# A layer pair with a selective scan: last chunk's step sizes, copies of the row windows, and plain transposes

## The edit

Five things are altered. The last chunk's step sizes are finished by VectorE at step 11 of batches 1 to 4, one operation for each of the two parts in each batch; ScalarE's exponentials and logarithms for them go to steps 3 and 7 of batch 1, and ScalarE waits for the result ahead of batch 6. The copy to `xcur` goes; SyncE copies six windows of 44 tokens of each batch into `xw`, for batches 0 and 1 ahead of the fills with zeros, later two batches ahead. `turn` makes one transpose of 128 columns out of each two products with the identity, six in place of twelve. In the prologue, batch 0's turns come one place later, its `pro2` and `pro_b` later still, the counts of ties earlier, and ScalarE loads the table of Exp by a one-element instruction; two products of 512 columns with the identity stand ahead of the batches. The loads of the first two experts' weights go behind the broadcast of batch 5. Two buffers, `ekt` and `xsT`, share memory with `dga`.

```diff
@@ -109,7 +109,7 @@
         yg = xnf[:, 1536:2048].rearrange("p (j l) -> p j l", j=2)
         t1 = hb[:, 0:512].rearrange("p (h l) -> p h l", h=NH2)
         bands = [xnTw[:, :], hb[:, 1936:1936 + 4 * GW]]
-        xcur = sb("xcur", [P, NH2, XW])
+        xw = sb("xw", [P, 2, NH2, WN, 2, 64])
         bcur = sb("bcur", [BG, XW])
         ccur = sb("ccur", [BG, L])
         NCOL = cols.shape[1]
@@ -123,7 +123,7 @@
         dga = sb("dga", [P, 1024])
         brep = sb("brep", [P, P])
         brow = sb("brow", [P, P])
-        ekt = sb("ekt", [P, SLOTT * E1])
+        ekt = dga[:, 0:SLOTT * E1]
         blank = sb("blank", [P, ROW1])
         ident = sb("ident", [P, P])
         cfs = sb("cfs", [P, 129 + 128 + 128 + 128 + 1])
@@ -224,7 +224,7 @@
         w2f = w2b[:, :, :, :].rearrange("p a c d -> p (a c d)")
         xs = xnT[:, 0:8 * ROW1].rearrange("p (k r) -> p k r", k=8)
         ys = w1f[:, 4 * P:8 * P].rearrange("p (k d) -> p k d", k=4)
-        xsT = sb("xsT", [P, 2, P])
+        xsT = dga[:, SLOTT * E1:SLOTT * E1 + 2 * P].rearrange("p (a d) -> p a d", a=2)
         w1s = xm[:, 0, 0:2 * HID].rearrange("p (a h) -> p a h", a=2)
         b1t = sb("b1t", [P, E1, HC])
         b1s = sb("b1s", [P, 2, HC])
@@ -270,7 +270,7 @@
         names = ("waits_past "
                  "rows_at0 rows_at1 rows_at2 rows_at3 ld_i ld_s sum_ready norm_ready norm_root shift_ready norm2_ready ld_c ld_cv ld_w ld_late pe_done dve_done wconv_ready act_link dve_link pool_link "
                  "ps_ready ps_free psd_ready psd_free ab_ready scanned dw_ready c_out c_in00 c_in01 c_in10 c_in11 z_pool z_dve y_done "
-                 "bw_done bd_in0 bd_in1 xcur_ready rest_ready sp_ps sp_free pro_x pro_xe pro_bt pro_bte bd_ready ld_p brow_ps brow_sb bias_in dg_ready "
+                 "bw_done bd_in0 bd_in1 xw_in rest_ready sp_ps sp_free pro_x pro_xe pro_bt pro_bte bd_ready ld_p brow_ps brow_sb bias_in dg_ready "
                  "cb_ready m_ready t1_ready yg_ready dn_ready dn_evac "
                  "u_ready h_ready d_ready w1_in0 w1_in1 w2_in0 w2_in1 w_mid b2_in layer0 rows_x gates_ready rows_g moe_zero hot_ready cp_ready id_ready "
                  "xg_in0 xg_in1 xg_in2 xg_in3 xg_in4 xg_in5 xg_in6 xg_in7 xg_ps xg_sb ye_ready added0 added1 rows_in0 rows_in1 row_sum "
@@ -575,13 +575,14 @@
                         finish(b - 1)
                     if s - 1 in own_steps(b):
                         mult(b, par, s - 1, last)
-                    if b == 0 and s < 12:
+                    if b == 0 and s < 4:
                         dve.wait_ge(S["dve_link"], link.n)
-                        if s < 4:
-                            add_log(2 + s)
-                        elif s >= 8:
-                            last_steps(s - 8)
-                        dve_at["steps" if s > 3 else "logs"] = link.n
+                        add_log(2 + s)
+                        dve_at["logs"] = link.n
+                    if 0 < b < 5 and s == 11:
+                        dve.wait_ge(S["dve_link"], link.n)
+                        last_steps(b - 1)
+                        dve_at["steps"] = link.n
                     if s == 2:
                         correction(b)
                     if s == 3 and FIRST_E < b <= FIRST_E + AHEAD:
@@ -926,7 +927,22 @@
 
             sp.wait_ge(S["norm2_ready"], 4)
             sp.dma_start(rows.rearrange("(p t) r -> p t r", p=P)[:, :, 0:P], xn[:, :, :]).then_inc(S["rows_x"], 16)
-            sp.wait_ge(S["pool_link"], 3)
+            def windows(b):
+
+                if b > 0:
+                    sp.wait_ge(S["xw_in"], b * 96)
+                of = xm[:, :, b * L:(b + 1) * L]
+                to = xw[:, b % 2, :, :, :, :]
+                for q in range(WN):
+                    for j in range(2):
+                        first = int(q + j == 0)
+                        at = STARTS[q] + P * j - 1
+                        sp.dma_start(to[:, :, q, j, first:WK], of[:, :, at + first:at + WK]).then_inc(S["xw_in"], 16)
+
+            sp.wait_ge(S["pool_link"], 4)
+            sp.wait_ge(S["psd_free"], 4 + 2)
+            for b in range(2):
+                windows(b)
             for e in range(E0):
                 sp.dma_start(moe[e].rearrange("(p k) d -> p k d", p=P), blank[:, None, 0:P].broadcast_to([P, NT, P])
                              ).then_inc(S["moe_zero"], 16)
@@ -976,17 +992,19 @@
                             sp.wait_ge(S["z_dve"], by_dve(b - 2, 8 * k + 7))
                     sp.dma_start(cbc[par][:, 2048 * k:2048 * (k + 1)], crows[par, 2048 * k:2048 * (k + 1)].partition_broadcast(P)
                                  ).then_inc(S[f"c_in{par}{k}"], 16)
+                if b + 2 < NB:
+                    windows(b + 2)
 
             c_spread(0)
             sp.wait_ge(S["gates_ready"], 1)
             sp.dma_start(rows.rearrange("(p t) r -> p t r", p=P)[:, :, P:ROW], gts[:, :, :]).then_inc(S["rows_g"], 16)
 
-            c_spread(1)
-            sp.wait_ge(S["dve_link"], dve_at["steps"])
-            for e in range(2):
-                weights(e)
-            for b in range(2, NB):
+            for b in range(1, NB):
                 c_spread(b)
+                if b == 5:
+                    sp.wait_ge(S["dve_link"], dve_at["steps"])
+                    for e in range(2):
+                        weights(e)
             sp.wait_ge(S["z_pool"], by_pool(6, 15))
             sp.wait_ge(S["ab_ready"], 7 * 16)
             sp.dma_start(b2r, b2_0.rearrange("e d -> (e d)").partition_broadcast(P).rearrange("p (e d) -> p e d", e=E0)
@@ -1125,15 +1143,12 @@
 
                 for h in range(NH2):
                     o = M0[:, q * DI + h * P:q * DI + (h + 1) * P] if q < 2 else M1[:, h * P:(h + 1) * P]
-                    for j in range(2):
-                        at = STARTS[q] + P * j
-                        m = pe.matmul(o[64 * j:64 * j + 64, :], xcur[:, h, at:at + 64], ident[:, :], start=True, stop=True,
-                                      skip_group_check=True)
+                    m = pe.transpose(o, xw[:, b % 2, h, q, :, :].rearrange("p j c -> p (j c)"), ident[:, :])
                 return m
 
             def pro1a(b):
 
-                pe.wait_ge(S["xcur_ready"], b + 1)
+                pe.wait_ge(S["xw_in"], (b + 1) * 96)
                 if b > 0:
                     pe.wait_ge(S["dn_evac"], b)
                 if b > 0:
@@ -1151,7 +1166,7 @@
                     pe.wait_ge(S["ld_p"], 13 * 16)
                     pe.wait_ge(S["pool_link"], 6)
                 for h in range(NH2):
-                    pe.matmul(M1[:, L:2 * L], wbc[:, h, :], xcur[:, h, 1:1 + L], start=(h == 0), stop=(h == NH2 - 1),
+                    pe.matmul(M1[:, L:2 * L], wbc[:, h, :], xm[:, h, b * L:(b + 1) * L], start=(h == 0), stop=(h == NH2 - 1),
                               skip_group_check=True)
                 turn(b, 2).then_inc(S["pro_x"], 1)
 
@@ -1340,10 +1355,10 @@
                 opening(g)
                 if g in COUNT_AT:
                     count(COUNT_AT.index(g))
-                if g == 52:
+                if g == 50:
                     count_ties(0)
                     count_ties(1)
-                if g == 55:
+                if g == 52:
                     count_ties(2)
 
             def widen(j):
@@ -1368,14 +1383,12 @@
                         m = pe.matmul(bank[q][:, :], wup2[:, h * P:(h + 1) * P],
                                       z2p[:, 2 * j:2 * j + 2, K - 1:K - 1 + L], start=True, stop=True)
                     m.then_inc(S["psd_ready"], 1)
-                    if j == NC - 1 and q == 0:
+                    if j == NC - 1 and q == 1:
                         pe.wait_ge(S["rows_x"], 16)
                         pe.wait_ge(S["sum_ready"], 1)
                         pe.wait_ge(S["sp_free"], 6)
                         pro1a(0)
                         pro1b(0)
-                    if j == NC - 1 and q == 1:
-                        pro2(0)
 
             def steps(j):
 
@@ -1394,6 +1407,8 @@
                         m = pe.matmul(o[:, :], wll[:, kh, h * P:(h + 1) * P], xm[:, kh, j * CH:(j + 1) * CH],
                                       start=(kh == 0), stop=(kh == NH2 - 1))
                     m.then_inc(S["sp_ps"], 1)
+                    if j == NC - 1 and h == 0:
+                        pro2(0)
 
             for j in range(NC):
                 widen(j)
@@ -1410,6 +1425,8 @@
             pro3(0)
             pe.wait_ge(S["dg_ready"], 2)
             pe.wait_ge(S["dve_link"], dve_at["place"])
+            for _ in range(2):
+                pe.matmul(bank[5][:, :], ident[:, :], ident[:, None, :].broadcast_to([P, 4, P]), start=True, stop=True)
             for b in range(NB):
                 main(b, b % 2, b < NB - 1)
             for m in range(2):
@@ -1746,16 +1763,6 @@
             link(nc.scalar.activation(invat[:, :], invat[:, :], ACT.Copy, scale=-1.0))
             link(nc.scalar.activation(nega[:, :, :], nega[:, :, :], ACT.Copy, scale=-1.0))
 
-            def rows_now(b):
```

(37 more changed lines are left out.)

## The computation

```python
Xn = layernorm(layernorm(x))                       # (8, 256, 128)
X_main = silu(causal_conv(Xn @ W_up1.T) + conv_b)  # 256 channels, 4 taps
pp = X_main @ W_ll.T + b_ll
delta = softplus(pp[..., :256])                    # the step sizes
Bm, Cm = pp[..., 256:272], pp[..., 272:]
A = -exp(A_log)
A_bar = exp(delta[..., None] * A)
B_bar = (A_bar - 1) / (delta * A) * delta * Bm
H_t = A_bar_t * H_(t-1) + X_main_t * B_bar_t       # over the 256 tokens of a batch
Y = sum_n(C_t * H_t) * silu(Xn @ W_up2.T)
x = x + Xn_in + Y @ W_down.T + b_down + experts(Xn)  # 8 experts, each takes its 512 best tokens
# then the second layer: retention and 16 experts, 2 for each token
```

## Baseline

| | before |
|---|---|
| time, median of 3 runs | 564.65 us (562.9 to 569.03) |
| the profiled execution's own time | 563.26 us |
| its span | 561.4 us |
| TensorE busy | 501.7 us (89%) |
| VectorE busy | 405.5 us (72%) |
| GpSimd busy | 366.9 us (65%) |
| ScalarE busy | 326.6 us (58%) |
| chain that ended last | PE 72%, DVE 14%, DMA 4%, issue 4%, ACT 3% |

### Profiler output for the unedited kernel

How to read it: one execution, slowest core, us unless ns; L and a number is a source line. 1 busy time by engine, 2 the same in 40 slices (tenths; PEclk the granted TensorE clock), 3 DMA queues, 4 the chain that set the end, 5 groups by cost and what they waited for, 6 DMA issues and landing times.

```text
span 561.4 us, 14195 instructions
## 1 busy us (share of the span) xinstructions
PE 501.7 (89%) x4743; PEld 359.5 (64%) x4744; DVE 405.5 (72%) x1007; ACT 326.6 (58%) x794; POOL 366.9 (65%) x333
## 2 busy tenths in 40 slices
PE   2999987869999999999899999896799899999980
PEld 0733445546667676666566776453567899999970
DVE  6456649898989999999982345588676766666664
ACT  2687679757898988987234335056755444444420
POOL 3278685778799999999786777602667145455550
PEclk9999996879999999999999999997999899999995
DMA  7899923070642615527526546797111222222107
GB/s 222 141 181 346 295 90 90 8 289 5 218 137 94 229 20 219 148 100 245 170 58 178 175 151 204 214 369 259 44 47 55 53 52 57 61 60 54 50 10 224
DMA packets 70639, 78.93 MB, mean 141 GB/s; under 512 B 18225, under 2 KB 56232, under 8 KB 67642
## 3 DMA queue, kind: packets, MB, share of 16 engines
q1 hardware_dynamic: 63850, 65.28, 37.4%
q0 software_dynamic: 5392, 11.76, 8.5%
q10 hardware_dynamic: 1344, 1.18, 0.7%
HBM read 56.65 MB, written 22.59 MB: 141 GB/s over the span
## 4 chain that ended last, share of the span: by engine, by line
PE 72%; DVE 14%; DMA 4%; issue 4%; ACT 3%; POOL 1%; SPq 1%; DVEq 0%; POOLq 0%; ACTq 0%
PE banks L1203 10%; PE banks L1213 10%; PE banks L1667 9%; PE banks L1654 8%; PE banks L1430 5%; PE banks L1290 5%; PE banks L1364 3%; DVE arena L571 3%; PE banks L1130 2%; PE banks L1394 2%; PE banks L1450 2%; PE banks L1507 2%; PE banks L1154 1%; DVE hbuf L769 1%; PE banks L1188 1%
## 5 line engine op out<-in xcount | busy, mean ns | idle before, releaser
L2117 POOL TENSOR_TENSOR arena<-arena,bd 128x512 f32<-128x512 f32 x121 | 153.5, 1296 | 26.2 <-DVE arena L571 20.4
L571 DVE TENSOR_TENSOR_SCAN arena<-banks,arena 128x256 f32<-128x256 f32 x256 | 154.9, 668 | 10.0 <-PE banks L1203 9.9
L1791 ACT ACTIVATE arena<-delta,nega 128x256 f32<-128x256 f32 x256 | 109.8, 497 | 29.1 <-PE banks L1213 20.2
L2213 POOL DMA_INDIRECT pair_rows<-w1b,xnT x48 | 50.1, 1044 | 58.3 <-DVE w1b L858 51.2
L1667 PE MATMUL banks<-arena,hbuf 128*128 x384 | 54.7, 285 | 0.7 <-issue 0.2
L1654 PE MATMUL banks<-xsT,xm 128*128 128x128 f32 x384 | 51.1, 276 | 0.8 <-DVE acc L832 0.8
L1667 PEld LDWEIGHTS banks<-arena,hbuf 128*128 128x128 f32 x384 | 46.5, 191 | 3.5 <-issue 2.0
L1654 PEld LDWEIGHTS banks<-xsT,xm 128*128 128x128 f32 x384 | 46.6, 192 | 1.4 <-DVE acc L832 1.0
L1203 PE MATMUL banks<-xnT,xnw 44*128 44x172 f32 x384 | 39.8, 343 | 6.0 <-DVE arena L571 3.4
L2161 POOL DMA_INDIRECT expert_rows<-gate,zbuf x32 | 35.2, 1099 | 14.8 <-issue 8.8
L1879 ACT ACTIVATE hbuf<-banks,colv 128x512 f32<-128x512 f32 x32 | 22.0, 688 | 37.5 <-PE banks L1290 36.8
(11 more groups left out here) (313 smaller groups left out, 989.7 us busy)
## 6 DMA issues: line engine op xcount, KB each, us to landing
bd<-c_rows SPq DMA_DIRECT2D x16, 1024.0 KB, 9.1
expert_rows<-blank SPq DMA_DIRECT2D x8, 1024.0 KB, 9.1
xnT<-expert_rows SPq DMA_DIRECT2D x4, 1024.0 KB, 5.1
bd<-in_w SPq DMA_DIRECT2D x4, 1024.0 KB, 13.9
arena<-in_w SPq DMA_DIRECT2D x4, 1024.0 KB, 14.2
slots_in<-blank POOLq DMA_DIRECT2D x1, 3120.0 KB
xnT<-slots_in SPq DMA_DIRECT2D x48, 65.0 KB
xnw<-expert_rows SPq DMA_DIRECT2D x3, 1024.0 KB
```

What stands on the lines that cost most here:

```text
L571: m = V.tensor_tensor_scan(ring[:, s, r, :], dw_view(s)[:, 2 * (s % 2) + r, :], ring[:, s, r, :], 0.0, ALU.add, ALU.mult)
L1791: m = nc.scalar.activation(ring[:, s, r, :], delta[:, half(s), bass.ds(b * L, L)], ACT.Exp, scale=negs[:, half(s), n:n + 1])
L2117: nc.gpsimd.tensor_tensor(ring[:, s, :, :], ring[:, s, :, :], c_view(par, s), ALU.mult).then_inc(S["z_pool"], 1)
L2213: nc.gpsimd.indirect_dma_start(out=yd, out_offset=bass.IndirectOffsetOnAxis(ap=xs[:, u, P:P + 1].bitcast(I32), axis=0), in_=ys[:, u % 4, : ...
```

## Timing with the edit

New time over old: 1.008, so slower.

The changed kernel takes 570.86 us as the median of 19 runs (562.38 to 581.84), the kernel before 564.94 us (559.0 to 569.03, 19 runs on the same chips). The ratio of their undisturbed runs, by which every kernel is judged here, is 1.008 with a 95% interval of 1.0047 to 1.0112, slower by 0.8%, while the medians count every run and therefore lie further apart.

The account below looks back on a forecast made before the run. VectorE was taken to bound batch 0 and TensorE the later batches, with VectorE and GpSimd nearly full. Savings of 7 + 3 + 1 = 11 us off 564.65 us gave 553.5 us, between 547 and 561.5 us.

Parts of the forecast that it names:

- 7 + 3 + 1 = 11 us: Whole kernel: 7 us from batch 0, 3 from cheaper turns, 1 at the start of the scan, off 564.65 us.
- Batch 0 shorter by 7 us: Batch 0: 5.2 us of step sizes leave the chain; with issue gaps and ScalarE no longer held, 7 us shorter.
- The start of the scan: Start of the scan: the earlier table load and counts of ties give perhaps 1 us.
- VectorE gets 1.3 us more in each of batches 1 to 4: Batches 1 to 4: VectorE, with about 1.2 us to spare per batch, gets about 1.3 more, limiting the turns' saving.
- the 5.2 us moved: Batch 0: the last chunk's step sizes on VectorE's chain, 1.72, 2.25 and 1.27 us, taken out by the change.
- Six transposes save 0.88 us in a batch: Turns on TensorE: 0.73 us instead of 1.61 in each of seven batches, 6 us at most; half counted, 3 us.
- The strongest way to the other side: Small copies push back fills and C's broadcast, GpSimd starts late, bands slip; near 571 us; slower by over 1%: 0.06.

## Afterwards

### Why the prediction was wrong

The change was forecast to bring the kernel from 564.65 to 553.5 us (7 + 3 + 1 = 11 us make 553.65); it came out slower, by a ratio of 1.008 (1.0047 to 1.0112). The main cause is one: the eight VectorE operations moved into batches 1 to 4 are held there while GpSimd runs its products, and last 15.58 us in place of 8.82. With these operations left out the changed kernel took 551.35 us, 0.9746 of the kernel before (0.9669 to 0.9823); with them in full, and GpSimd made to wait beside them, 553.92 us, 0.9915 of the kernel before as measured beside it (0.9883 to 0.9948). In the profiled executions the operations lengthen batches 1 to 4 by 16.40 us, and by 5.33 us when GpSimd waits: about two thirds of their price is the hold and what it sets off.

- **Batch 0 shorter by 7 us: right, and more.** It became 9.29 us shorter, from 30.56 to 21.27. The start of the scan, forecast 1 us earlier, came 4.99 us earlier by the first batch's sum over states, so that term was too small. TensorE's granted clock from 85 to 125 us was 0.96 where it had been 0.74, but that is not what made batch 0 short: with the eight operations left out it was 0.83, and batch 0 took 20.19 us.
- **VectorE gets 1.3 us more in each of batches 1 to 4, a quarter of the 5.2 us moved, which only halves what the turns save: this step failed.** The 5.2 us were the parts of three of the four pairs that lay on the chain in batch 0; all four lasted 8.82 us there. As work alone the 1.3 us were about right: with GpSimd paused the pairs take 5.58 us, 1.4 each. What the step left out is the hold. It took its price from a stretch in which GpSimd was busy for only 6.81 of 12.12 us: beside the operations in batch 0 it ran one product at a time and then waited up to 1.81 us for VectorE. In batches 1 to 4 GpSimd has products waiting at that step and runs three in a row, 3.7 to 4.2 us. VectorE's pairs took 5.35, 2.50, 4.16 and 3.57 us, nearly four each instead of 1.3, and the batches became 6.28, 1.04, 3.77 and 3.23 us longer than before. That the price is mostly a wait was shown by the same operations on an eighth of their columns: 12.12 us in sum, and a kernel as slow (ratio 1.0058), though there TensorE's clock also stayed low for longer. That GpSimd's products are what they wait for was shown by pausing GpSimd: 5.58 us.
- **Something the sum did not have: the clock.** TensorE waits behind the held pairs, and in batches 1, 3 and 4 its granted clock falls to the lower of its levels, 1.2 GHz (0.50 of full speed from 136 to 138 us). The two fills and two sums on the chain from 133.69 to 141.2 us took 7.53 us where they take 4.20 at the full clock. So part of the loss in these batches is not the hold itself but what comes behind it. In batch 2 the clock stayed full, and the batch became only 1.04 us longer. With GpSimd paused the clock from 125 to 150 us is 1.00 instead of 0.86, but it fell once in batch 4 too. What the clock costs was not measured apart from the hold.
- **Six transposes save 0.88 us in a batch, half of that counts: about right up to batch 5.** On the chain they took 0.81 us in place of 1.61. Without the eight operations the batches after batch 0 took 21.28, 22.35, 22.60, 22.90 and 22.90 us, where before they took 22.27 and then 22.98: 2.15 us in five batches, and hardly anything from batch 4 on. That VectorE lets no more through, as the forecast had it, fits with its 24.52 busy us of 25 there, but was not tested. In batch 6 nothing was gained: it took 21.83 us before and 22.3 to 25.1 in four kernels with these turns.
- **The strongest way to the other side named the window copies and the first broadcast of C: not the cause.** GpSimd did wait for that broadcast, but its first product starts at 92.38 us against 90.98 before, 1.4 us later, and the copies were in the kernel that took 551.35 us.
- **Nothing was put down for the stretch behind the scan.** The changed kernel is 0.46 us ahead when the sum over states of batch 6 opens and ends 2.5 behind. From there to the end the kernel before takes 312.6 us and the changed one 315.5; with the operations left out it is 316.4 us, with them on 64 columns 314.4, with GpSimd paused 314.4. So the rest of the change costs some 2 to 4 us there. Of the 3 us after the change, 0.87 lie in batch 6 and 1.8 in the last load, 7.93 us against 6.12. Which part of the change is behind it was not tested.

The trace of the kernel before had GpSimd's strings already. After the change the pairs start 5.5 to 5.7 us behind a mark that each batch has once, the eight products that open its sum over states. In batches 2 and 3 of the kernel before, with these marks at 156.87 and 179.85 us, GpSimd ran there (start us, length us):

```profile
162.09 14.82 POOL L2117 TENSOR_TENSOR arena<-arena,bd 128x512 f32<-128x512 f32 x12
...
183.69 3.73 POOL L2117 TENSOR_TENSOR arena<-arena,bd 128x512 f32<-128x512 f32 x3
```

The Trainium skill has the mechanism: SBUF — State Buffer, section "SBUF: two separate sides", says that VectorE and GpSimd share one pair of ports as "an exclusive lock, not a bandwidth split", which a VectorE operation needs when it has two SBUF inputs and GpSimd reads SBUF, or when it runs in a mode with two ports. The trace agrees for two inputs: such an operation of 64 columns took 3.09 us beside GpSimd's products, and one of 512 columns about 0.67 us with GpSimd paused. The longest hold, 5.02 us, was that of a plain operation with one SBUF input (`tensor_scalar`), 0.41 us where nothing held it; no run shows in which mode it ran. The scans, which read one input from PSUM, kept 0.67 us in the mean in every kernel, as the same page's section "Who interferes with whom" has it for at most one SBUF input outside such modes. By that page the lock is held for one instruction; here an operation was held for more than two of GpSimd's products of 1.24 us, and the pairs of 64 columns ended only with the string of three.

### What to carry to other kernels

An operation's length read in a stretch where GpSimd is half idle is not its length in a stretch where GpSimd is full. Before moving a VectorE operation that works from SBUF to SBUF, look up at its new place how long GpSimd's string of instructions is: that, and not the operation's size, may be most of its price. Operations with two SBUF inputs were held here, and so was a plain one with a single input. Where the operation must be there, let GpSimd wait for it; one wait turned this change from 1.008 into 0.9915 of the kernel before. It does not make the operation free: without the operations the ratio was 0.9746.

### What the runs showed of the hardware

- A VectorE operation of 64 columns and one of 512 columns, started 0.7 us into a string of GpSimd's, took 3.09 and 3.56 us, where the next like them took 0.21 and 0.68: both were held for about 2.9 us.
- With four such pairs, the end of the pair followed the end of GpSimd's string by 0.16 to 0.23 us (64 columns): VectorE's second operation of each pair came through only there. In one pair of 512 columns, in batch 2 after, an operation got through inside the string in 0.83 us.
- Pausing GpSimd cost it 0.70, 1.60, 2.03 and 2.03 us of waiting in batches 1 to 4 and saved VectorE 3.56, 1.23, 2.90 and 2.31 us there.
